# Two attention stages in one kernel: the second rewritten with the first's program of steps, the causal mask added on VectorE

### Which function is being tuned?

```python
def _L0_attn_a_ref(x, wq, wk_down, wv_down, wk_up, wv_up, wo):   # 8 heads of 128, 2 latent key/value heads of 32
    q = (x @ wq).reshape(Bq, Tq, N_KV, N_REP, HEAD_DIM)
    k = einsum('bkhl,ld->bkhd', (x @ wk_down).reshape(Bq, Tq, N_KV, D_LAT), wk_up)      # v likewise
    scores = jnp.where(causal, einsum('bqhrd,bkhd->bhrqk', q, k) * scale, finfo.min)
    y = einsum('bhrqk,bkhd->bqhrd', softmax(scores), v)
    return y.reshape(Bq, Tq, N_HEADS * HEAD_DIM) @ wo

def _L0_attn_b_ref(x, wq, wk, wv, wo):                            # 2 heads of 64, rotary positions
    q, k = _rope(split_heads(x @ wq.T) * qk_scale), _rope(split_heads(x @ wk.T) * qk_scale)
    attn = softmax(einsum('bhtd,bhld->bhtl', q, k) + causal_mask)
    return einsum('bhtl,bhld->bhtd', attn, v).transpose(0, 2, 1, 3).reshape(B, T, D) @ wo.T

# x: 8 batches of 512 tokens of 128 numbers; the ffn is a mixture of 8 experts, top 2
x = x + attn_a(layernorm(x)); x = x + ffn(layernorm(x))
x = x + attn_b(layernorm(x)); x = x + ffn(layernorm(x))
```

### Which lines change?

The first attention's program becomes a function `attention(kind)` that writes both. For the second it runs one unit of two heads per batch, in 20 steps, with five groups of scores instead of ten: the two heads' values and their sums are written by separate matmuls into the two halves of the partitions of two banks, the minus-maximum goes in as a row of the second stack, sums are inverted by logarithm, exponential and one correction in place of the reciprocal, normalising moves to ScalarE, and the hardware loop goes. The stacks have two buffers, the probabilities seven, the router's rows one. In both attentions the matmuls that add the causal mask go; VectorE adds the mask and takes the maximum in one instruction for each query tile, which writes the sum back to PSUM. The stage's semaphores are shared and cleared between the two. The expert stages are as they were.

```diff
-    c["causal"] = np.where(k > q, np.float32(MASKED), np.float32(0)).astype(np.float32)
+    causal = np.where(k > q, np.float32(MASKED), np.float32(0)).astype(np.float32)
+    c["causal_row"] = np.concatenate([np.zeros((P, (TPB - 1) * P), np.float32), causal], axis=1)
...
-        def attention_a():
...
+        def attention(kind):
+
+            A = kind == "a"
+            H, U, DV = (4, 2, DA) if A else (2, 1, DB)
+            NQ = BATCH * U
+            UT = 20 // U
+            GROUPS = 10 if A else 5
+            ST_STEP = 1 if A else 4
+            S_STEP = 1 if A else 2
             LEAD = 16
+            PASSES = ((3 * DV, 3 * DV + 1),) if A else ((P, P), (DV, DV + 1))
+            ROW = PASSES[-1][0]
+            RING_S = 3 if A else 2
             RING_V = 3
+            RING_P, OWN_P = (20, 8) if A else (7, 7)
+            RING_R = 2 if A else 1
             PIECES = 3 * EARLY
+            COPIES = 3
+            K_COPIES = 3
+            VALUES = 11 if A else 20
+            STACK = -20 if A else -23
+            MAX_T, NEG = (-5, -4) if A else (-6, -5)
 
             FOLD = -30
+            FIRST, LAST = -48 if A else -72, 20 * (BATCH - 1) + 62
+
+            PREP = (dict(xt=-40, q0=-34, v=-31, k=-27, q1=-24) if A else
+                    dict(load=-70, part0=-52, part1=-51, xt=-38, qa=-35, qb=-34, ka=-33, kb=-32, v=-31, q_rope=-34, k_rope=-32))
+            SEND = {f"send{i}": 54 + (i if A else i // 2) for i in range(8)}
+            BATCH_STEPS = dict(stats=-48, aggr=-47, lnexp=-46, newton=-45, norm=-44, **PREP,
+                               fin=30, add=31, r_norm0=37 if A else 39, r_norm1=38 if A else 40, rt=41 if A else 42, logit=43, score=45, choose0=45, choose1=46,
                                choose2=47, choose3=48, pair=48, choose4=49, weigh0=50, count=51, weigh1=52, place0=52,
+                               place1=53, weigh2=53, **SEND)
+            BANK_ROUNDS = (("xt", "q0", "v", "k", "q1") if A else ("xt", "qa", "qb", "ka", "kb", "v")) + ("fin", "rt", "logit", "count")
+            ORDER_0 = dict(q0=-34, k=-33, q1=-32, v=-31) if A else {}
 
             def batch_at(tau, what):
                 n, rest = divmod(tau - BATCH_STEPS[what], 20)
                 return n if rest == 0 and 0 <= n < BATCH else None
 
             def quad_at(tau, offset):
+                q, rest = divmod(tau - offset, UT)
                 return q if rest == 0 and 0 <= q < NQ else None
 
+            def group_at(tau, first, step):
+
+                q, rest = divmod(tau - first, UT)
+                j, odd = divmod(rest, step)
+                return (q, j) if odd == 0 and j < GROUPS and 0 <= q < NQ else None
+
+            def parts(j):
+
+                if A:
+                    return (("big", (j,)) if j < H else ("two", (j - H,)) if j < 2 * H else ("pair", (2 * (j - 2 * H), 2 * (j - 2 * H) + 1)))
+                return ("pair", (0, 1)) if j == 4 else ("two" if j % 2 else "big", (j // 2,))
+
+            def spans(j):
+
+                what, heads = parts(j)
+                h = heads[0]
+                return ([(h, 3, 0)] if what == "big" else [(h, 2, 0), (h, 0, 3 * P)] if what == "two" else
+                        [(g, 1, 2 * P * a) for a, g in enumerate(heads)])
...
+                    k_hi, k_lo = T("k_hi", [P, SEQ], F32R), T("k_lo", [P, SEQ], F32R)
+                    q_stack = [T(f"q_stack{a}", [P, RING_S, H, SEQ], F32R) for a in range(2)]
+                    k_stack = [T(f"k_stack{a}", [P, RING_S, H, SEQ], F32R) for a in range(2)]
+                    cos, sin = T("cos", [P, SEQ]), T("sin", [P, SEQ])
+                    rot = [T(f"rot{a}", [P, SEQ]) for a in range(3)]
+                    xn, xrT = rot[0][:].rearrange("p (t d) -> p t d", d=D), rot[1][:]
+                    halves = T("halves", [P, 2, TPB, D])
+                mx = T("mx", [P, 2, TPB, H])
+                neg_max = T("neg_max", [H, SEQ], F32R)[:] if A else q_stack[1][96:96 + H, 0, 0, :]
+                z_inv = T("z_inv", [P, SEQ])
...
                     def scores(q, j):
-                        slot, out = GROUPS * q + j, ps_s[(GROUPS * q + j) % 2]
-                        k = q % RING_S
-                        if j < QUAD:
-                            pe.wait_ge(stacked[j], stack_count(j, q))
-                        if q == 0 and j == 0:
-                            pe.wait_ge(masks_set, 1)
+                        slot, out, k = GROUPS * q + j, ps_s[(GROUPS * q + j) % 2], q % RING_S
+                        what, heads = parts(j)
+                        if what == "big":
+                            pe.wait_ge(stacked[heads[0]], stack_count(heads[0], q))
                         wait(pe, s_free, slot - 1)
-                        tiles = ([(j, 3, 0)] if j < QUAD else [(j - QUAD, 2, 0), (j - QUAD, 0, 3 * P)] if j < 2 * QUAD else
-                                 [(2 * (j - 2 * QUAD) + a, 1, 2 * P * a) for a in range(2)])
-                        for h, qt, col in tiles:
-                            pe.matmul(out[:, col:col + (qt + 1) * P], q_stack[0:KS, k, h, bass.ts(qt, P)],
-                                      k_stack[0:KS, k, 0:(qt + 1) * P], start=True, stop=True)
-                        for h, qt, col in tiles:
-                            mm = pe.matmul(out[:, col + qt * P:col + (qt + 1) * P], ident_r[:], causal_r[:],
-                                           start=False, stop=True, skip_group_check=True)
+                        for h, qt, col in spans(j):
+                            for a, (rows_in_s, _) in enumerate(PASSES):
+                                mm = pe.matmul(out[:, col:col + (qt + 1) * P], q_stack[a][0:rows_in_s, k, h, bass.ts(qt, P)],
+                                               k_stack[a][0:rows_in_s, k, key(h), 0:(qt + 1) * P],
+                                               start=(a == 0), stop=(a == len(PASSES) - 1))
                         mm.then_inc(s_full, 1)
 
                     def scores_t(q, j):
-                        slot, out = GROUPS * q + j, ps_st[(GROUPS * q + j) % 2]
-                        k = q % RING_S
+                        slot, out, k = GROUPS * q + j, ps_st[(GROUPS * q + j) % 2], q % RING_S
                         if j == 0:
                             pe.wait_ge(max_in, 16 * (q + 1))
                         wait(pe, st_free, slot - 1)
-                        tiles = ([(j, 0, 0)] if j < QUAD else [(j - QUAD, 1, 0), (j - QUAD, 3, 3 * P)] if j < 2 * QUAD else
-                                 [(2 * (j - 2 * QUAD) + a, 2, 2 * P * a) for a in range(2)])
-                        for h, kt, col in tiles:
-                            mm = pe.matmul(out[:, col:col + (TPB - kt) * P], k_stack[0:KX, k, bass.ts(kt, P)],
-                                           q_stack[0:KX, k, h, kt * P:SEQ], start=True, stop=True)
+                        for h, qt, col in spans(j):
+                            kt = 3 - qt
+                            for a, (_, rows_in_st) in enumerate(PASSES):
+                                mm = pe.matmul(out[:, col:col + (TPB - kt) * P], k_stack[a][0:rows_in_st, k, key(h), bass.ts(kt, P)],
+                                               q_stack[a][0:rows_in_st, k, h, kt * P:SEQ], start=(a == 0), stop=(a == len(PASSES) - 1))
                         mm.then_inc(st_full, 1)
...
                     def values(q, piece):
 
-                        b, g = divmod(q, G)
+                        b, g = divmod(q, U)
                         sums, kts = ((True, (0,)), (False, (0,)), (True, (1,)), (True, (2, 3)), (False, (1,)), (False, (2, 3)))[piece]
                         out = ps_z if sums else ps_y
                         if piece == 0:
                             pe.wait_ge(masked, GROUPS * (q + 1))
                             pe.wait_ge(v_ready, b + 1)
-                            if q == 0:
+                            if A and q == 0:
                                 pe.wait_ge(w_ready, 2)
                             wait(pe, y_ready, q)
                         for kt in kts:
-                            for h in range(QUAD):
-                                left = ones[:] if sums else v[:, b % RING_V, kt * G + g, :]
+                            for h in range(H):
+                                left = ones[:] if sums else v[:, b % RING_V, 2 * kt + (g if A else h), :]
                                 mm = pe.matmul(out[h * DV:(h + 1) * DV, kt * P:SEQ], left, head_prob(q, h, kt),
                                                start=(kt == 0), stop=(kt == TPB - 1), skip_group_check=True)
...
+                        elif w in ROPES:
+                            if w == "qa":
+                                pe.wait_ge(xt_ready, n + 1)
+                                if n == 0:
+                                    pe.wait_ge(w_in, 16 * len(w_loads))
+                            mm = pe.matmul(out[:], (wq if w[0] == "q" else wk)[:, bass.ts("ab".index(w[1]), P)], xT[:],
+                                           start=True, stop=True)
```

(163 more changed lines are left out.)

920 lines of the change are left out of this document (152 added, 768 removed).

### What does the profiler show before the change?

One profiled execution on the slowest core, in us unless ns is written; L12 is line 12 of the kernel. 1 busy time (PEld: TensorE's weight loads), 2 busy tenths in 40 slices (PEclk: granted clock), 3 DMA queues, 4 the chain that ended last, 5 costly groups with the idle time before them and its releaser, 6 DMA issues. The chain is left out here.

```text
span 1289.6 us, 22985 instructions
## 1 busy us (share of the span) xinstructions
PE 1016.7 (79%) x5984; PEld 747.7 (58%) x5985; DVE 770.2 (60%) x2286; ACT 483.8 (38%) x1071; POOL 434.3 (34%) x574
## 2 busy tenths in 40 slices
PE   5899999999734999999447887788773199999980
PEld 3655656556323888888324554454452088888870
DVE  4556866667362666666354657656665366666655
ACT  2455545545522555555102211222121055555540
POOL 0123445555561333333212233334433223333330
PEclk8788998889856999999767856777766599999995
DMA  5222232332211111111131213221120111111106
GB/s 152 75 73 66 72 85 77 83 83 73 69 34 38 45 43 43 40 42 45 52 80 40 57 51 82 71 76 33 51 65 19 42 38 43 41 43 42 41 23 195
DMA packets 82413, 78.17 MB, mean 61 GB/s; under 512 B 15295, under 2 KB 60106, under 8 KB 82344
## 3 DMA queue, kind: packets, MB, share of 16 engines
q1 hardware_dynamic: 69416, 58.38, 18.0%
q0 software_dynamic: 8704, 16.87, 4.0%
q10 hardware_dynamic: 4224, 2.10, 0.6%
HBM read 28.71 MB, written 21.18 MB: 39 GB/s over the span
## 5 line engine op out<-in xcount | busy, mean ns | idle before, releaser
L1799 POOL DMA_INDIRECT by_token<-sb_y_out,sb_to_row x144 | 141.4, 982 | 334.5 <-DVE sb_y_out L1791 303.4
L1748 PE MATMUL ps_ey<-sb_w_all,sb_h_hi 128*128 x576 | 144.1, 282 | 3.5 <-DVE sb_y_out L1791 3.5
L1749 PE MATMUL ps_ey<-sb_w_all,sb_h_lo 128*128 x576 | 144.1, 283 | 0.0
L1776 DVE TENSOR_TENSOR sb_h_lo<-ps_eh,sb_h_hi 128x512 fp32r<-128x512 f32 x144 | 99.6, 692 | 48.7 <-ACT sb_h_hi L1759 48.6
L1782 DVE SCALAR_TENSOR_TENSOR sb_h<-ps_eg,sb_up 128x512 f32<-128x512 f32 x144 | 99.6, 692 | 26.0 <-PE ps_eg L1740 9.3
L1748 PEld LDWEIGHTS ps_ey<-sb_w_all,sb_h_hi 128*128 128x128 f32 x576 | 108.8, 189 | 10.0 <-issue 4.4
L1749 PEld LDWEIGHTS ps_ey<-sb_w_all,sb_h_lo 128*128 128x128 f32 x576 | 109.1, 189 | 6.0
L1546 POOL DMA_INDIRECT gathered<-sb_rows_b,sb_at_row_b x64 | 63.6, 994 | 109.4 <-DVEq L1487 92.3
L1766 ACT COPY sb_y_low<-ps_ey 128x128 f32<-128x128 f32 x144 | 38.2, 265 | 161.8 <-PE ps_ey L1749 161.8
L1762 ACT COPY sb_up<-ps_eu 128x512 f32<-128x512 f32 x144 | 84.6, 588 | 18.3 <-PE ps_eu L1737 2.8
L1791 DVE TENSOR_TENSOR sb_y_out<-ps_ey,sb_y_low 128x128 f32<-128x128 f32 x144 | 42.0, 292 | 82.3 <-ACT sb_y_low L1766 82.3
(11 more groups left out here) (347 smaller groups left out, 2468.8 us busy)
## 6 DMA issues: line engine op xcount, KB each, us to landing
sb_xg<-gathered SPq DMA_DIRECT2D x144, 64.5 KB, 1.8
sb_q_stack_a<-sb_q_hi_a SPq DMA_DIRECT2D x128, 64.0 KB, 2.0
sb_w_raw_a<-in_w_ffn SPq DMA_DIRECT2D x19, 256.0 KB, 4.5
sb_q_stack_a<-sb_q_lo_a SPq DMA_DIRECT2D x64, 64.0 KB, 2.0
sb_parts_b<-by_token SPq DMA_DIRECT2D x16, 256.0 KB, 3.2
sb_q_stack_b<-sb_q_hi_b SPq DMA_DIRECT2D x32, 128.0 KB, 2.4
sb_q_stack_b<-sb_q_lo_b SPq DMA_DIRECT2D x32, 128.0 KB, 2.4
sb_parts_out<-by_token SPq DMA_DIRECT2D x16, 256.0 KB, 4.2
```

Of the source, the lines that this page charges most:

```text
L1748: pe.matmul(ps_y[:, 0:2 * D], h_hi[:, k, cols], W_all[:, w_d], start=(c == 0), stop=False)
L1749: mm = pe.matmul(ps_y[:, 0:2 * D], h_lo[:, k, cols], W_all[:, w_d], start=False, stop=(c == FC - 1))
L1776: dve.tensor_tensor(h_lo[:, k, :], ps_h[:], h_hi[:, k, :].bitcast(F32), ALU.subtract).then_inc(hl_done, 1)
L1799: pool.indirect_dma_start(by_token, bass.IndirectOffsetOnAxis(ap=to_row[:, k:k + 1], axis=0), y[:, k, :], None, bounds_check=2 * TOKENS - ...
```

### What were the times without the change?

| | |
|---|---|
| Time, median of three runs (lowest, highest) | 1292.59 us (1288.27, 1296.24) |
| Profiled execution, its own time / span in the trace | 1291.31 us / 1289.6 us |
| TensorE matmul busy | 1016.7 us, 79% |
| VectorE busy | 770.2 us, 60% |
| ScalarE busy | 483.8 us, 38% |
| GpSimd busy | 434.3 us, 34% |
| mean granted TensorE clock | 0.837 |
| first gather of the first / of the second expert stage | 400.4 us / 1025.6 us |
| first load of the second attention | 637.8 us |

### What happened to the run time?

Change in run time: +0.78%.

| | before | after |
|---|---|---|
| Time, median (lowest, highest) | 1290.18 us (1280.07, 1296.35) | 1301.63 us (1288.28, 1306.51) |
| Span of the profiled execution | 1289.6 us | 1300.4 us |
| TensorE / VectorE / ScalarE / GpSimd busy | 1016.7 / 770.2 / 483.8 / 434.3 us | 994.4 / 719.5 / 510.2 / 437.5 us |
| First attention, to the first gather of the experts | 400.4 us | 395.6 us |
| First expert stage, to the first load of the second attention | 237.4 us | 238.6 us |

The ratio after to before is 1.0078, 95% interval 1.0057 to 1.0099. The stages are read from the first gathers (after: 395.6 and 1035.0 us) and the first load of the second attention (634.2 us). The 10.8 us between the two spans are -4.8 in the first attention, +12.9 in the second, and +2.7 in the expert stages, whose program is the same.

A forecast was written before the change was run, and what follows sets the result against it. TensorE was taken to bound the first attention, and chains between engines the second; 1292.6 less 44 us in the first and 64 us in the second gave 1185 us, range 1145 to 1240.

The forecast's parts named there:

- The second attention falls from 38 to 30 us per batch, since preparation, scores and values overlap: Second attention: overlapping work of different batches saves 8 us per batch, eight times, 64 us.
- TensorE keeps 24 us per batch, VectorE 21, so 30 us per batch: Second attention: engine work left per batch after removing causal and select matmuls, reciprocal and normalising on VectorE; 30 us expected.
- strongest counter-case: Both attentions: combined instruction costs twice a reduction, single row buffers keep the second at 38 us; about 1320 us, slower 0.05.
- Filling and emptying stay about as long: Second attention: the start and end of the stage, outside the steady batches, keep about their length.
- The causal matmuls cost 6 us per batch: First attention: 159 recorded causal matmuls hold TensorE for 34 of 200 us, 6 us per batch, which disappears.
- TensorE bounds the first attention, so 44 us are saved: First attention: TensorE, busy 32.4 of 35 us, bounds a batch; 29 to 30 us after, 5.5 us saved eight times.
- Add and maximum in one costs what a reduction costs: First attention, VectorE: add and maximum in one instruction estimated at the 686 ns of a 128x512 reduction from PSUM.

### Why was the prediction wrong: a ring through the only row buffer, and a busy time that was not TensorE's cost?

The kernel was forecast to fall from 1292.6 to 1185 us and rose by 0.8%. The main cause is the router's single row buffer in the rewritten second attention, whose content now lives for a whole turn. With two buffers for the router's rows, and otherwise the same program but for the room that they need, the kernel took 1246.7 us, 0.967 of the time before (0.962 to 0.972), where the change as made took 1301.6 us.

- **"The second attention falls from 38 to 30 us per batch, since preparation, scores and values overlap": this step failed.** It compared the engines' work, 24 us of TensorE and 21 us of VectorE per batch, and left out a ring of dependences. A batch's rows are written by ScalarE, scattered by GpSimd at the end of the routing, and only when the eight scatters have landed may ScalarE write the next batch's rows into the one buffer. The list of steps has the first write in step 39, the last scatter in step 57 and the next batch's write in step 59, so 20 steps hold the whole routing, 10.2 us of issuing scatters and their landing. One turn took 45.6 us (786.5 to 832.1), and while it takes that long, no engine's work can make the stage quicker. The kernel before had one row buffer there as well; but it routed in one piece, the rows had landed some 25 us after they were written (820.0 to 845.3), and the buffer then stood free for some 16 us. ScalarE lost 40.0 us in four batches to the wait, with exponentials and bank copies queued behind it. The stage took 400.8 us instead of 387.9. With the second buffer it took 342.8 us, at 30.8 us per batch on average. The mean period of the kernel as changed, 37.7 us, is that of before (38.0), so the gain failed to come in the turns, and the 12.9 us of loss lie in the stage's two ends.
- **"TensorE keeps 24 us per batch, VectorE 21, so 30 us per batch": the 30 was met once the ring was open (30.8), but in part by luck.** TensorE's 24 us were its old work less the causal and select matmuls, by their durations; what the change adds stands nowhere. The sums got matmuls of their own: values and sums together are 256 matmuls with 70.0 us in the stage, where one set of 128 with 38.0 us had done. TensorE was busy for 31.3 us per batch after the change and for 28.5 with the second buffer, 32.4 before; VectorE's 21 us came out (21.8). And 30.8 us is a mean with a last turn of 20 us; the turns in the middle took 35.9 us with two buffers, 43.2 with one and 41.3 before. What holds them at 36 us stays open.
- The words of the strongest counter-case, "single row buffers keep the second at 38 us", name the mechanism, and the mean period stayed at 37.7 us; it was given as one part of an unlikely case, where the list of steps already has the buffer's two ends 18 of 20 steps apart.
- **"Filling and emptying stay about as long": wrong by 14 us.** From the stage's first load to the first inverse it takes 86.0 us, where it was 79.2 to the first reciprocal; from the last one to the experts' first gather 50.6 instead of 43.0 us. The emptying is the ring again: with two buffers it takes 39.5 us. The filling stays longer with two buffers as well (87.8 us); why was not tested.
- **"The causal matmuls cost 6 us per batch": the term of the sum was mis-sized, two to four times.** It was read from busy time, in which a short matmul's duration of 277 ns lies mostly over its neighbours'. Put back on top of the change, 136 of them in 200 us raised TensorE's busy time by 8.7 us, 64 ns each (107 ns if the clock, 0.91 instead of 0.88, is charged to them as well), and all 256 of the stage raised it by 11.8 us, 46 ns each. That is 1.5 to 3.4 us for the 32 of a batch, and the stage ended at 397.3 us instead of 395.6. A warning of the same kind stands in the Trainium skill ("Perfetto Trace Analysis", Identifying the Most-Contended Engine): the busy share of matmuls is not a good measure of how close a kernel is to the roofline, the limit of the chip, because they are pipelined. The Trainium skill gives about 81 ns per matmul for a stream of pairs of weight load and matmul at 128 columns ("TensorE: Matmul & The Clock Gate", Back-to-back issue gap); by that figure the 256 of the stage would be an estimated 21 us. The 46 to 107 ns measured here lie around it.
- **"TensorE bounds the first attention, so 44 us are saved": failed.** The stage went from 400.4 to 395.6 us. TensorE and VectorE share its pace: with 29% less of VectorE's busy time (maxima over 64 columns only) it ended 20 us earlier, with 29 us less of TensorE's (values and sums of two key tiles left out) 15 us earlier, with both 33 us. So what a removed matmul frees is in good part waited away at the score banks, 11.0 us in 200 us before and 19.3 after, 12.4 with the causal matmuls put back, 31.3 with fewer values. The clock was lower beside that: 0.91 before, 0.88 after, 0.82 with fewer values. How much of the lost gain is waiting and how much is the clock was not separated.
- "Add and maximum in one costs what a reduction costs": 700 against 686 ns, but each of 32 tiles per batch also has a 140 ns instruction that reads the accumulator, so the one instruction of the program is two on the engine. It mattered little, as the instruction behind the read starts together with it: with plain maxima and no mask at all the stage ended at 391.5 us. The split of these few microseconds stays open, since two runs of the same first attention (395.6 and 398.1 us) differ by as much.

### What carries over to other kernels?

When a loop is rewritten as a list of steps, go through every buffer and follow it from its first write to the landing of its last read, with the work of other batches that the engines' in-order programs have in between. That time, divided by the number of buffers, is what the period can't go below, however idle the engines are. The bare chain is too kind a measure: with little beside it the turn took 26.5 us here, among the other batches' work 45.6. And the number of buffers alone says nothing: one had been enough while the routing stood in one piece. A single buffer whose writer stands in an in-order queue also stops all that stands behind it. Price a matmul by what it adds to the busy time when it is put in, not by its duration, and list what a change adds beside what it removes.

### What did the runs show of the hardware?

- A causal matmul of 128 columns has a duration of 277 ns in the trace and adds 46 to 107 ns to TensorE's busy time, by how it is counted.
- VectorE's add with maximum comes as two instructions, 700 ns on 128x512 in PSUM and 140 ns for reading the maximum out; the instruction behind the read starts with it (both at 802.28 us).
- Eight indirect scatters on GpSimd take 10.2 us to issue (820.2 to 830.4), some 0.97 us each with 0.30 us between them, and ScalarE goes on 1.7 us after the last.
- TensorE's mean granted clock in the first attention, between its levels of 1.2 and 2.4 GHz, was 0.88 of full speed after the change, 0.91 with 136 more short matmuls in 200 us, 0.82 with fewer matmuls of values, where TensorE waited longer, and 0.91 too with plain maxima and no mask.
